# Another order of work in the stage that joins context attention, routing and the shared expert

## What was changed

- TensorE: the lower products of half m - 1 (one half later than before) run right behind the scores of the next half, in the place of the first up product. The turns of xn3 and xn2 stand ahead of the first and second up product, and ranks and gates behind them, ahead of the products with Vc.
- Ranks move from the end of an even half to the odd half after it, into another PSUM bank (bank 0, behind the logits), and the next scores wait until they have been read.
- VectorE: `shared_y`, `low_part` and the second norm stand ahead of `shared_h`; the logits and the ranks' slots follow it.
- ScalarE: the copy of the turned xn3 stands ahead of the silu. Behind the last half, the ends of the pipeline follow the same order.
- SyncE: the base rows of a batch entry are stored a half later.

```diff
--- before.py
+++ after.py
@@ -66,7 +66,7 @@
 CAP = BATCH * TOKENS + GROUP
 BLOCKS = -(-(BATCH * TOKENS * TOP_K // GROUP + EXPERTS - 1) // 4) * 4
 LIST_BLOCKS = BATCH * TOKENS // GROUP
-RANKS_AT = 0
+RANKS_AT = 320 + HALF * EXPERTS
 COUNTS_AT = RANKS_AT + TILES * EXPERTS
 ID_COL, GATE_COL = DIM, DIM + 1
 ROW = GATE_COL + EXPERTS
@@ -682,8 +682,8 @@
                 if n < EXPERTS - 1:
                     sp.wait_ge(low_made, n + 1)
                     load_weights(n + 2, n % 2)
-                if n >= LAG + 2 and n % 2 == 0:
-                    store_base((n - LAG) // 2 - 1)
+                if n >= LAG + 3 and n % 2 == 1:
+                    store_base((n - LAG - 3) // 2)
 
             sp.wait_ge(tails_ready, 1)
             for e in range(EXPERTS):
@@ -699,7 +699,7 @@
             sp.wait_ge(low_made, EXPERTS + 1)
             for k in range(BUFS):
                 load_expert(Block(0, k))
-            for b in range((HALVES - LAG) // 2 - 1, BATCH):
+            for b in range((HALVES - LAG - 4) // 2 + 1, BATCH):
                 store_base(b)
             for quad in range(1, BLOCKS // BUFS):
                 for k in range(BUFS):
@@ -942,19 +942,25 @@
                 dve.wait_ge(cs_made, n + 1)
                 nc.vector.tensor_reduce(neg_max[:], ps[:, 0, 0:HALF * KEYS].rearrange("p (t k) -> p t k", k=KEYS), AX.X, ALU.max,
                                         negate=True).then_inc(neg_ready, 1)
-                if n >= 3 and n % 2 == 1:
-                    route_ranks(n // 2 - 1)
                 if n >= 1:
                     norm3(n - 1, b - (1 - s), 1 - s)
+                if m >= 1:
+                    shared_y(m - 1)
                 if not last:
                     tile_moments(n + 1, stats, stat2, var2, mv2)
+                if n >= 1:
+                    low_part(n - 1, 1 - n % 2)
                 if n == 0:
                     dve.wait_ge(ff_bias_in, 48)
                     nc.vector.tensor_scalar(b3_sb[:], b3_sb[:], W_SCALE, None, ALU.mult)
+                if not last:
+                    norm(n + 1, mv2, rs2, rstd2, xn2, [(turned2, n + 1)], xn2_ready)
                 if m >= 0:
                     shared_h(m)
-                if not last:
-                    norm(n + 1, mv2, rs2, rstd2, xn2, [(turned2, n + 1)], xn2_ready)
+                if n >= 1:
+                    keep_logits(n - 1)
+                if n >= 3 and n % 2 == 1:
+                    route_ranks(n // 2 - 1)
                 dve.wait_ge(cp_ready, n + 1)
                 nc.vector.reciprocal(row_rec[:], row_sum[:]).then_inc(rec_ready, 1)
                 dve.wait_ge(rec_ready, n + 1)
@@ -969,14 +975,9 @@
                 wait_apart(dve, x2_ready, n + 1)
                 tile_moments(n, stats3, stat3, var3, mv3)
                 if n >= 1:
-                    keep_logits(n - 1)
                     shared_x_low(n - 1)
                 if n >= 2 and n % 2 == 0:
                     route_logits(n // 2 - 1)
-                if n < HALVES:
-                    low_part(n, n % 2)
-                if m >= 0:
-                    shared_y(m)
 
             def norm3(n, b, s):
 
@@ -1037,9 +1038,9 @@
 
                 of = slice(TILES * part, TILES * part + TILES)
                 dve.wait_ge(ranked, part + 1)
-                link(nc.vector.tensor_tensor(t8a[:], ps[:, 3, RANKS_AT:RANKS_AT + TILES * EXPERTS].rearrange("p (t e) -> p t e", e=EXPERTS),
+                link(nc.vector.tensor_tensor(t8a[:], ps[:, 0, RANKS_AT:RANKS_AT + TILES * EXPERTS].rearrange("p (t e) -> p t e", e=EXPERTS),
                                              per_tile(next_at[:]), ALU.add))
-                link(nc.vector.tensor_tensor(next_at[:], next_at[:], ps[:, 3, COUNTS_AT:COUNTS_AT + EXPERTS], ALU.add))
+                link(nc.vector.tensor_tensor(next_at[:], next_at[:], ps[:, 0, COUNTS_AT:COUNTS_AT + EXPERTS], ALU.add))
                 for k in range(TOP_K):
                     link(nc.vector.tensor_tensor(t8b[:], t8a[:], oh[k][:], ALU.mult))
                     link(nc.vector.tensor_reduce(slot_f[:, k, of], t8b[:], AX.X, ALU.add))
@@ -1053,11 +1054,13 @@
 
             each_half(dve, step)
             norm3(HALVES - 1, BATCH - 1, 1)
+            shared_y(HALVES - 3)
+            low_part(EXPERTS - 1, 1)
             shared_h(HALVES - 2)
             keep_logits(HALVES - 1)
+            route_logits(BATCH - 1)
             shared_h_low(HALVES - 2)
             shared_x_low(HALVES - 1)
-            route_logits(BATCH - 1)
             route_ranks(BATCH - 1)
             shared_y(HALVES - 2)
 
@@ -1209,10 +1212,10 @@
                 lastp.then_inc(cp_ready, 1)
                 act.wait_ge(cp_turned, n + 1)
                 nc.scalar.copy(cpT[:], ps[:, 3, :]).then_inc(cpT_copied, 1)
+                if not first:
+                    copy_xT(n - 1, 1 - s, turned3, 1, xT3, [(sx_lo_made, n - 1)] if n > 1 else [], xT3_copied)
                 if n - LAG >= 0:
                     shared_sil(n - LAG)
-                if not first:
-                    copy_xT(n - 1, 1 - s, turned3, 1, xT3, [(sx_lo_made, n - 1)] if n > 1 else [], xT3_copied)
                 if not last:
 
                     copy_xT(n + 1, 1 - s, turned2, 1, xT2[1 - s], [], xT2_copied)
@@ -1249,11 +1252,11 @@
                 nc.scalar.activation(gate_probs[:], logits[:], ACT.Exp).then_inc(exp_done, 1)
 
             each_half(act, step)
+            copy_xT(HALVES - 1, 1, turned3, 1, xT3, [(sx_lo_made, HALVES - 1)], xT3_copied)
             shared_sil(HALVES - 2)
-            copy_xT(HALVES - 1, 1, turned3, 1, xT3, [(sx_lo_made, HALVES - 1)], xT3_copied)
             shared_h_high(HALVES - 2)
+            gate_exp(BATCH - 1)
             shared_x_high(HALVES - 1)
-            gate_exp(BATCH - 1)
             split_weights(EXPERTS, 0, EXPERTS // 2 + 1)
             shared_sil(HALVES - 1)
             shared_h_high(HALVES - 1)
@@ -1540,7 +1543,8 @@
                 first, last_ = not inner and s == 0, not inner and s == 1
                 pe.wait_ge(xT2_copied, n + 1)
                 if not first:
-                    pe.wait_ge(lg_kept, n - 1) if not isinstance(n, int) else need(pe, lg_kept, n - 1)
+                    need(pe, lg_kept, n - 1)
+                    need(pe, ids_ready, (n - 2) // 2)
 
                 nc.tensor.matmul(ps[:, 0, 0:HALF * KEYS].rearrange("p (t k) -> p t k", k=KEYS), ones[:],
                                  g0[:, bass.ds(KEYS * b, KEYS)].unsqueeze(1).broadcast_to([1, HALF, KEYS]), start=True, stop=True)
@@ -1550,36 +1554,34 @@
                         last = nc.tensor.matmul(S, xT2[s][:, c, P * t:P * t + P], G[:, c, bass.ds(KEYS * b, KEYS)], start=False,
                                                 stop=(c == CHUNKS - 1), skip_group_check=True)
                 last.then_inc(cs_made, 1)
-                if n - LAG >= 0:
-                    shared_up(n - LAG, 0)
+                if n - LAG >= 1:
+                    shared_down(n - LAG - 1)
                 if first:
                     pe.wait_ge(pads, 2)
                 pe.wait_ge(cp_ready, n + 1)
-                if n >= 3 and n % 2 == 1:
-                    pe.wait_ge(ids_ready, n // 2)
                 for t in range(HALF):
                     last = nc.tensor.transpose(ps[:, 3, P * t:P * t + P], cp[:, t, :], ident[:])
                 last.then_inc(cp_turned, 1)
                 if not first:
-                    pe.wait_ge(xT2_copied, n + 1)
                     turn(n - 1, xn3[1 - s], 1, xn3_ready, xT3_copied, turned3)
                 if n - LAG >= 0:
+                    shared_up(n - LAG, 0)
+                if not first:
+                    pe.wait_ge(xT3_copied, n)
+                if not last_:
+                    turn(n + 1, xn2, 1, xn2_ready, xT2_copied, turned2)
+                if n - LAG >= 0:
                     shared_up(n - LAG, 1)
+                if n >= 3 and n % 2 == 1:
+                    rank(n // 2 - 1)
+                if not first:
+                    gates(n - 1)
+                if n - LAG >= 0:
                     pe.wait_ge(s_sil, n - LAG + 1)
                 pe.wait_ge(cpT_copied, n + 1)
                 for t in range(HALF):
                     last = nc.tensor.matmul(ps[:, 4 + t // 2, 256 * (t % 2):256 * (t % 2) + 256], cpT[:, P * t:P * t + P], Vc[:, b, :], start=True, stop=True)
                 last.then_inc(cv_made, 1)
-                if not first:
-                    pe.wait_ge(xT3_copied, n)
-                if not last_:
-                    turn(n + 1, xn2, 1, xn2_ready, xT2_copied, turned2)
-                if not first:
-                    gates(n - 1)
-                if n - LAG >= 0:
-                    shared_down(n - LAG)
-                if n >= 2 and n % 2 == 0:
-                    rank(n // 2 - 1)
 
             PARTS = ((w_hi, 0), (w_lo, 0), (w_hi, 1))
 
@@ -1615,17 +1617,19 @@
                 pe.wait_ge(chosen, part + 1)
                 need(pe, ids_ready, part)
                 for d in range(TILES):
```

(10 more changed lines are left out.)

## What the kernel has to compute

```python
x = x + xattn(layernorm(x), ctx)            # 77 keys, softmax over them
xt = layernorm(x)
scores = softmax(xt @ gate_w.T)             # 8 experts
top_vals, top_idx = top_k(scores, 2)
z = (silu(xt @ sw1 + sb1) * (xt @ sw3 + sb3)) @ sw2 + sb2   # shared expert
y = sum over e of combine[:, e] * expert_e(xt)
return x + y + z
```

## Where the time went without the edit

| | us |
|---|---|
| measured, median of 3 (lowest, highest) | 982.69 (982.49, 986.59) |
| profiled execution, its own time | 987.9 |
| span of its records | 986.2 |
| joined stage, half 3 (from its first score product) | 604.9 to 630.1 |
| half 4 | 630.1 to 655.3, VectorE busy 18.1, TensorE 18.8, granted clock 0.90 |
| half 5 | 655.3 to 681.1, VectorE busy 17.4, TensorE 22.9, granted clock 0.70 |
| half 6 | 681.1 to 706.2 |
| half 7 | 706.2 to 731.7 |
| first up product in half 4, in half 5 (12 matmuls each) | 2.59, 4.41 |
| bias addition on GpSimd, one half | 2.36 |

### Its profile

The page is one execution under the profiler, slowest core; times in us unless marked ns, Lnnn a source line. Parts: engine busy times, 40 slices in busy tenths (PEclk is TensorE's granted clock), DMA queues, the critical chain, the costliest instruction groups (busy, mean ns, idle before and its releaser), DMA issues.

```text
span 986.2 us, 28477 instructions
## 1 busy us (share of the span) xinstructions
PE 835.6 (85%) x10852; PEld 561.1 (57%) x10852; DVE 655.1 (66%) x1552; ACT 445.4 (45%) x755; POOL 328.4 (33%) x338
## 2 busy tenths in 40 slices
PE   2989989999999989998997787878786499999991
PEld 1645445555555555555555565656553389888881
DVE  6657677777777777777753467676757267666661
ACT  0322235555555555555564243535352155555551
POOL 5110001111111111111112232656567247667666
PEclk9999999999999999999999586878797699999996
DMA  5599541212213131312000330414246656676652
GB/s 165 170 189 202 146 131 36 72 46 61 56 42 76 31 75 38 76 33 65 4 4 18 110 105 23 130 56 156 72 162 162 175 111 108 103 119 112 105 87 22
DMA packets 96515, 90.07 MB, mean 91 GB/s; under 512 B 13283, under 2 KB 87984, under 8 KB 96256
## 3 DMA queue, kind: packets, MB, share of 16 engines
q1 hardware_dynamic: 79744, 70.89, 27.3%
q0 software_dynamic: 16640, 17.36, 10.2%
HBM read 46.93 MB, written 38.65 MB: 87 GB/s over the span
## 4 chain that ended last, share of the span: by engine, by line
PE 48%; DVE 21%; DMA 11%; issue 11%; POOL 5%; ACT 2%; POOLq 1%; SPq 1%; ACTq 0%; DVEq 0%
DVE mx L787 11%; PE banks L1414 10%; PE banks L1364 5%; PE banks L1340 5%; PE banks L1599 4%; POOL y L551 3%; PE banks L1329 3%; DMA y<-xn,blk_rows 2%; DMA y<-xn,w_raw 2%; PE banks L1365 2%; PE banks L1550 2%; PE banks L1360 2%; PE banks L1387 2%; PE banks L1442 2%; DMA y<-s_h,w_raw 2%
## 5 line engine op out<-in xcount | busy, mean ns | idle before, releaser
L787 DVE TENSOR_REDUCE mx<-banks 128x1 f32<-128x320 f32 (+2 forms) x576 | 279.5, 523 | 105.4 <-PE banks L1365 65.0
L1166 ACT ACTIVATE probs<-banks 128x640 f32<-128x640 f32 (+1 forms) x288 | 207.9, 775 | 177.9 <-PE banks L1395 157.4
L1414 PE MATMUL banks<-probs,v 128*32 128x128 f32 (+2 forms) x3840 | 128.9, 269 | 0.3
L1662 PE MATMUL banks<-xT,w_hi 128*128 128x256 f16 x640 | 112.5, 274 | 2.2 <-issue 2.0
L1414 PEld LDWEIGHTS banks<-probs,v 128*32 128x32 f32 x3840 | 90.0, 109 | 26.8 <-issue 4.5
L439 POOL TENSOR_TENSOR x_rows<-x_rows,att 128x256 f32<-128x256 f32 x32 | 23.1, 722 | 226.6 <-DVE att L830 226.6
L1364 PE MATMUL banks<-k_stack,q_stack 128*64 128x128 f16 x768 | 86.7, 237 | 11.8 <-DVE mx L787 1.9
L1365 PE MATMUL banks<-k_stack,q_stack 128*64 128x192 f16 (+1 forms) x768 | 86.7, 244 | 1.7 <-issue 1.7
L1662 PE MATMUL banks<-xT,w_lo 128*128 128x256 f16 x320 | 87.7, 274 | 0.0
L432 POOL DMA_DIRECT2D q_stack<-mT x64 | 32.0, 505 | 153.0 <-DVE mT L807 152.8
L1364 PEld LDWEIGHTS banks<-k_stack,q_stack 128*64 128x64 f16 x768 | 41.5, 107 | 70.1 <-DVE mx L787 39.3
(11 more groups left out here) (206 smaller groups left out, 1692.6 us busy)
## 6 DMA issues: line engine op xcount, KB each, us to landing
w_raw<-in_w_all SPq DMA_DIRECT2D x9, 768.0 KB, 6.2
blk_rows<-slots SPq DMA_DIRECT2D x20, 265.0 KB, 3.2
w_raw<-slots SPq DMA_DIRECT2D x20, 265.0 KB, 3.3
k_stack<-qk_parts SPq DMA_DIRECT2D x72, 64.0 KB, 2.2
q_stack<-qk_parts SPq DMA_DIRECT2D x72, 64.0 KB, 2.3
v_rows<-v_out SPq DMA_DIRECT2D x16, 272.0 KB, 4.6
v<-v_rows SPq DMA_DIRECT2D x8, 544.0 KB, 4.5
v<-v_rows SPq DMA_DIRECT2D x16, 272.0 KB, 5.9
```

What stands on the lines that cost most here:

```text
L787: nc.vector.tensor_reduce(mx[:, pair, col:col + 1], WORK[r][:, 0:width], AX.X, ALU.max).then_inc(work_used[r], 1)
L1166: nc.scalar.activation(probs[q % 3][:, 2 * p:2 * p + 2, 0:width], ST[p][:, :, 0:width], ACT.Exp, scale=SCALE).then_inc(exped[p], 1)
L1414: last = nc.tensor.matmul(PO[32 * k:32 * k + 32, bank, at:at + tokens.stop - tokens.start], V[hf][:, which, key_tile, h * VW:h * VW + 32], ...
L1662: last = nc.tensor.matmul(ps[:, base + r, GROUP * m:GROUP * m + GROUP], w[:, e, which, c, P * m:P * m + P], (x_lo if lo else x_hi)[r][:, c ...
```

## On the chip

New time over old: 1.0366, so slower.

| | before | after |
|---|---|---|
| measured, median, us | 984.28 | 1020.5 |
| ratio, 95% interval | | 1.0366 [1.0334, 1.0399] |
| span of the profiled execution, us | 986.2 | 1019.9 |
| first to last of the 8 maxima of the joined stage, us | 161.3 | 183.8 |
| last maximum to the last slots, us | 37.9 | 51.8 |

The kernel became 36 us slower. Up to the first maximum of the joined stage the two traces lie within 0.1 us (549.88 and 549.85 us from the start). From there the loop over the halves loses 22.5 us and its end 13.9 us, together 36.4. The spans of the two profiled executions differ by 33.7 us, so what follows the last slots gives 2.7 us back. The odd half 3 and the even half 2 take the same time as before (22.6 against 22.9, 30.9 against 31.1).

What follows compares the result with a forecast made beforehand. The joined stage was taken as bound by a loop of VectorE and TensorE. Even halves win 1.3 us, but late ranks make pairs lose some 5 us in all and the tail 2 to 3: 989 us, range 975 to 1000.

Steps and rivals of the forecast that it cites:

- the side: Sign of the forecast for the whole kernel: slower 0.55, within 0.5% 0.2, faster by over 0.5% 0.25.
- some 5 us in the loop: Joined stage, loop over the halves: each pair of halves loses 1 to 3 us, some 5 us in all.
- late ranks: Odd half: ranks some 16 us later push GpSimd's stores into the next norm's scale, 2 to 3 us late per pair.
- the tail: End of the joined stage: one more lower product before the last ranks loses 2 to 3 us.
- the exchange of orders: Waits in an even half, second norm ahead of h: 5.8 us for 7.1, so 1.3 us won; less in odd halves.
- the waits for scores and for the high part of h vanish: VectorE in half four: lower products off the path to the next scores remove waits of 2.70 and 1.48 us.
- VectorE waits 3.7 us for turn and up product: VectorE before h: norm first, so it waits 1.08 + 2.59 = 3.7 us where it waited 2.89.
- Gates and context products: TensorE, behind the second up product: 1.85 and 1.79 us, about 1.6 covered by h and logits, leaving 2.1 us.
- A product behind idling: TensorE idles while the scale is late; a product behind such idling took 4.4 instead of 2.6 us.

## Looking back

### Why the prediction had the side right and the size wrong

The prediction was 989 us, in a range of 975 to 1000; measured were 1020.5 us, 36 us slower than before where some 6 were forecast. (Its terms, some 5 us in the loop and 2 to 3 in the tail, add up to 7 to 8.) The side was right partly by luck: the loss was put down to late ranks and the tail, while the exchange of orders that made most of it stood in the sum as a gain of 1.3 us in an even half.

**The main cause.** The change puts the turn of the second norm ahead of the second up product on TensorE, and gates and ranks ahead of the context products, while VectorE makes the second norm ahead of h. That norm needs a scale from GpSimd, and the scale stands at the end of GpSimd's list, behind four row stores and a bias addition: in halves 4 and 6 it ends 12.0 us behind the half's maximum on VectorE. So scale, norm, turn, up product, h, gates, context products and the next moments run one after the other. The kernel before made the up product and h while GpSimd was busy; there the scale in half 4 ended 6.7 us behind the maximum, at 639.56, when h had just begun (639.41). Its line in the timeline of the kernel before:

```profile
638.52 1.04 POOL L457 TENSOR_TENSOR rs<-var_eps,halves_neg 128x4 f32<-128x4 f32 x1
```

This order alone, put into the kernel before, took it from 983.1 to 1030.4 us (ratio 1.0456 [1.0411, 1.0501]); the place of the products put back in the changed kernel, with logits and slots behind the addition of the context result, took it from 1020.5 to 994.9 us and the loop from the first to the last of the eight maxima from 183.8 to 157.1 us, under the 161.3 of before. The second up product does not use what the turn makes; in half 4 the last thing that it did need, the addition that frees its PSUM bank, ended at 645.99, before TensorE fell idle at 648.53. It waited because TensorE takes its matmuls in the order in which they are written. The Trainium skill says this in "PSUM — Partial Sum Buffer", section "Engine vs sequencer instructions": the queues of the other compute engines are strict FIFO, and matmuls start and complete in program order. The trace agrees: TensorE was idle for 6.06 us with the second up product ready to run behind the turn.

Step by step:

- *The lower products leave the path to the next scores, so the waits for scores and for the high part of h vanish (2.70 and 1.48 us).* Right. Both are gone from the changed trace. With the products first, the ranks early and the old order at the end put back, the changed kernel took 979.4 us (ratio to before 0.9955 [0.9929, 0.9981]) and its loop 150.2 us, 11 us less than before, so the gain that the lower products' new place brings together with the rest of the new order on VectorE was there, and was lost under the rest. How it splits between them was not measured.
- *With the norm ahead of h, VectorE waits 3.7 us for turn and up product where it waited 2.89.* This is the term that failed. The wait in half 4 was 6.51 us, since the turn took 1.94 and the product 4.35 us; and in front of it VectorE waited 3.56 us for GpSimd's scale before it could begin the norm. The old wait of 2.89 us had covered that scale, so exchanging the order did not exchange 2.89 for 3.7: it put 10.1 us (3.56 + 6.51) in its place, 2.6 of them because turn and product ran slower behind the idle time (1.94 and 4.35 us against 1.08 and 2.59). The sum compared the waits for one producer and left out of them that VectorE's new first operation had a slower producer of its own; a late scale stood in it only as an effect of the ranks.
- *Gates and context products, now behind the up product, leave a wait of 2.1 us.* Nearly right in half 4 (0.19 + 1.62 us), but missed in half 1, which has no up product: it took 23.0 us instead of 15.4, with VectorE idle for 5.29 us in front of the logits and 3.41 in front of the context result.
- *Ranks that come half a pair later make GpSimd's stores, and so the scale, 2 to 3 us late, once a pair.* The lateness is there, and larger, but most of it had another cause. In half 4 the scale ended 12.0 us behind the maximum, where it was 6.7 before; with the ranks put back early it still ended 11.0 us behind, was waited for just as long (3.56 us), and the kernel took 1018.3 us. The stores and the bias addition stand ahead of that scale in GpSimd's list whenever the ranks are made. Late ranks in the kernel before cost 6.6 us (983.7 to 990.4; ratio 1.0064 [1.0026, 1.0102]), most of it in the end; in the changed kernel they are worth about 9 us, but only after the products have been put first (994.9 to 985.5 us).
- *A product behind idling takes 4.4 instead of 2.6 us.* Right in size (4.35 in half 4), but it was booked with the late ranks and not in the wait for h, where it belonged.
- *The tail, with one more lower product, loses 2 to 3 us.* It lost 13.9. The last choice of experts stands ahead of the low part of h, so the last lower products wait 8.05 us for it and the last ranks for them; the last turn stands ahead of both up products of the half before, and waits for GpSimd. With the products first and the ranks early, putting the old order back in the end took the end from 47.4 to 43.0 us and the kernel from 985.5 to 979.4. The 5 us by which it is still longer than the 37.9 of before were not traced by a run, so that part stays open; one more set of lower products stands in it.

### What to carry to other kernels

When two operations change places on an engine that runs its list in order, ask what the one that comes first waits for, along all engines, and not only what the other had waited for: an old wait may be the cover for a slower producer. Put work that is ready ahead of work whose producer is late, on each engine; here moving two products ahead of one turn (and of the ranks and gates behind it), with logits and slots on VectorE put back too, was worth 26 us. A change of many orders is best read part by part: this one had a gain of some 11 us in its loop, by one profiled execution each, which only the runs with parts of it undone brought to light.

### What the runs showed of the hardware that was not expected

A normalising of VectorE (four operations from the rows in SBUF, 1.38 to 1.47 us in the changed kernel where no addition ran beside it) took 4.12 us at 675.48 in the changed kernel, while GpSimd added the bias to rows of an earlier half (lines of the timelines):

```profile
675.48 4.12 DVE L900 TENSOR_SCALAR xn<-x_rows,mv,rs 128x256 f32<-128x256 f32 x4
```

```profile
676.76 2.36 POOL L501 TENSOR_TENSOR x_rows<-x_rows,b_all 128x1024 f32<-128x1024 f32 x1
```

VectorE lost 2.7 us, about the length of GpSimd's addition; nearly all of it lies in the third of the four operations, 3.15 us from 676.13. At 734.03, behind the last maximum, it was 4.11 us beside another addition, and TensorE waited 1.55 us for it. The loss at 675.48 is the whole growth of half 5 and more: its waits fell by 0.8 us and it still took 1.8 us longer. In the kernel before the same addition (657.25 us) ran mostly while VectorE waited for the scores. With the products first and the ranks early, the addition met the slots' arithmetic instead: one operation on 64 elements took 3.01 us (652.95) where its equals take 0.23. That the two engines get in each other's way is read from the times; no run moved the addition alone. The Trainium skill describes such a conflict in "SBUF — State Buffer", section "Who interferes with whom": VectorE in a mode that uses both of its ports, which a tensor_scalar can enter, contends with GpSimd for the pair that they share; whoever issues first has it for the whole instruction, and the other is blocked. The trace agrees in size. It shows neither the mode nor that order: the operation held up began at 676.13 in the profile, GpSimd's addition at 676.76.

TensorE's clock, as a mean over a half, was no guide (windows of half 4, before and then after; columns: busy us of PE, PEld, DVE, ACT and POOL with counts, then the granted clock, the DMA share and GB/s):

```profile
632.80:660.20 27.40, 20.96 (x128) 15.41 (x126) 19.10 (x57) 11.32 (x21) 19.72 (x17) 0.82 0.32 105
```

```profile
640.90:675.10 34.20, 19.69 (x112) 13.36 (x110) 19.18 (x59) 11.53 (x21) 19.79 (x19) 0.88 0.25 85
```

The mean rose from 0.82 to 0.88, and yet the one product on the path slowed from 2.59 to 4.35 us: behind 6.06 us of idle time the turn and the first eight of its matmuls ran at about half the speed (starts 0.43 us apart, 0.215 later in the same product, the two levels of 1.2 and 2.4 GHz).
